# Input projection of a state-space layer: tiles' short products paired, or each behind its long one

## The diff under test

The second copy of the last 64 features and of their weights goes, each tile's product over 64 follows directly upon its product over 128, and the first two tiles wait for both halves of the transposed input.

```diff
-        win_a, win_b = sb("win_a", [P, PROJ], c=a), sb("win_b", [P, PROJ], c=a)
+        win_a, win_b = sb("win_a", [P, PROJ], c=a), sb("win_b", [DB, PROJ], c=a)
...
-        xt_a, xt_b = sb("xt_a", [P, 2, GL], c=a), sb("xt_b", [P, 2, GL], c=a)
+        xt_a, xt_b = sb("xt_a", [P, 2, GL], c=a), sb("xt_b", [DB, 2, GL], c=a)
...
-        n_wa = 16 * 20
+        n_wa = 16 * 19
...
-                (win_a[:, :], A["w_in"][0:P, :]), (win_b[0:DB, :], A["w_in"][P:D, :]), (win_b[DB:P, :], A["w_in"][P:D, :]),
+                (win_a[:, :], A["w_in"][0:P, :]), (win_b[:, :], A["w_in"][P:D, :]),
...
-                        for r in ((0,), (0, DB))[half]:
-                            last = nc.scalar.copy((xt_a, xt_b)[half][r:r + rows, g % 2, :], tp[0:rows, :])
-                        last.then_inc(s_xt, 1)
+                        nc.scalar.copy((xt_a, xt_b)[half][:, g % 2, :], tp[0:rows, :]).then_inc(s_xt, 1)
...
-                        pe.wait_ge(s_xt, 2 * g2 + 1 + m)
+                        pe.wait_ge(s_xt, 2 * g2 + 2)
...
                     mmul(mm[m % 2][:, :], win_a[:, column(m):column(m) + P], xt_a[:, p, :], start=True, stop=False)
-                    if m % 2 == 1:
-                        for n in range(2):
-                            r, c0 = slice(n * DB, (n + 1) * DB), column(m - 1 + n)
-                            mmul(mm[n][:, :], win_b[r, c0:c0 + P], xt_b[r, p, :], start=False, stop=True).then_inc(s_mm, 1)
+                    mmul(mm[m % 2][:, :], win_b[0:DB, column(m):column(m) + P], xt_b[0:DB, p, :], start=False,
+                         stop=True).then_inc(s_mm, 1)
```

## The computation

```python
h = _L0_tok_ref(x, L0_tok_weight)                       # [64, 128, 192]
zxbcdt = feature @ in_proj_w.T                          # feature = layernorm(h); 192 -> 1030
z   = zxbcdt[..., :384]
xBC = zxbcdt[..., 384:1024]
dt  = softplus(zxbcdt[..., -6:] + dt_bias)
xconv = sum(conv_w[:, k] * pad(xBC)[:, k:k + L] for k in range(4)) + conv_b
xBC = silu(xconv)                                       # then the chunked scan, y * silu(z), norm, out_proj
h = h + attention(layernorm(h)); h = h + experts(layernorm(h))
```

## Baseline

| | value |
|---|---|
| median of three runs | 1118.13 us |
| the profiled execution's own time | 1118.16 us |
| its span in the trace | 1116.4 us |
| mean granted TensorE clock | 0.935 of full speed |
| PE busy over the span | 940.0 us (84%) |
| DVE busy | 689.4 us (62%) |
| ACT busy | 580.9 us (52%) |
| chain that ended last | PE 41%, DVE 23%, ACT 12%, issue 12% |

### Its profile

The page is one execution under the profiler, slowest core; times in us unless marked ns, Lnnn a source line. Parts: engine busy times, 40 slices in busy tenths (PEclk is TensorE's granted clock), DMA queues, the critical chain, the costliest instruction groups (busy, mean ns, idle before and its releaser), DMA issues.

```text
span 1116.4 us, 20248 instructions
## 1 busy us (share of the span) xinstructions
PE 940.0 (84%) x5735; PEld 607.8 (54%) x5736; DVE 689.4 (62%) x2019; ACT 580.9 (52%) x1193; POOL 526.1 (47%) x628
## 2 busy tenths in 40 slices
PE   0677988888988998989998636999979999999995
PEld 0233554455544554455546424777657667677774
DVE  2568998999989989899886343676612221222220
ACT  2467886887768787787666213233223323323330
POOL 6214435356354464542425141433377777774462
PEclk9889998999989899899998757999989999999997
DMA  4910010011101111010001012343121222222220
GB/s 95 306 51 15 15 44 30 16 44 44 44 3 44 43 46 36 10 44 29 32 18 43 29 33 61 109 134 105 47 62 43 66 55 58 63 65 67 71 58 22
DMA packets 49996, 61.48 MB, mean 55 GB/s; under 512 B 22524, under 2 KB 41688, under 8 KB 49412
## 3 DMA queue, kind: packets, MB, share of 16 engines
q0 software_dynamic: 16704, 30.54, 9.5%
q1 hardware_dynamic: 28580, 24.93, 7.5%
q10 hardware_dynamic: 4640, 5.13, 1.6%
HBM read 36.24 MB, written 25.92 MB: 56 GB/s over the span
## 4 chain that ended last, share of the span: by engine, by line
PE 41%; DVE 23%; ACT 12%; issue 12%; POOL 6%; DMA 3%; SPq 1%; POOLq 1%; DVEq 0%; ACTq 0%
DVE xbc L1276 10%; PE mm L959 6%; PE cx L1095 5%; PE yb L1095 5%; PE mm L963 4%; PE mm L1083 4%; PE mm L1079 4%; PE sg L1079 3%; PE sg L879 2%; DMA xg<-hr_dram,ids 2%; DVE mix L1296 2%; POOL out_dram L566 2%; ACT xbc L669 2%; ACT rows_s L694 2%; ACT h L641 2%
## 5 line engine op out<-in xcount | busy, mean ns | idle before, releaser
L1276 DVE SCALAR_TENSOR_TENSOR xbc<-mm,cw,xbc 128x508 f32<-128x508 f32 (+2 forms) x240 | 175.2, 741 | 38.5 <-ACT xbc L669 32.9
L959 PE MATMUL mm<-xt_a,win_a 128*128 128x512 f32 x256 | 155.3, 691 | 45.4 <-DVE xbc L1276 35.1
L832 ACT ACTIVATE ht<-mm,b1s 128x256 f32<-128x256 f32 x102 | 44.8, 472 | 228.3 <-PE sg L1083 225.5
L547 POOL DMA_INDIRECT xg<-hr_dram,ids x80 | 78.6, 983 | 103.5 <-DVE res L1574 60.6
L669 ACT ACTIVATE xbc<-mm,cb,cw 128x512 f32<-128x512 f32 x80 | 58.8, 775 | 120.5 <-PE mm L963 120.5
L489 POOL TENSOR_TENSOR ybuf<-ybuf,zs 128x384 f32<-128x384 f32 x64 | 70.2, 1097 | 96.8 <-DVE ybuf L1309 96.8
L566 POOL DMA_INDIRECT out_dram<-osb,ids_s x80 | 82.5, 1031 | 60.8 <-DVE osb L1584 41.8
L1584 DVE TENSOR_TENSOR osb<-cx,res 128x192 f32<-128x192 f32 x40 | 14.3, 357 | 151.0 <-PE cx L1095 149.5
L1079 PE MATMUL mm<-fx_a,w1a_t 128*128 128x256 f32 x240 | 81.6, 423 | 7.7 <-issue 6.4
L1083 PE MATMUL mm<-fx_b,w1b_t 64*128 64x256 f32 x240 | 85.3, 436 | 0.0
L1083 PE MATMUL sg<-fx_b,w1b_t 64*128 64x256 f32 x240 | 85.2, 436 | 0.0
(11 more groups left out here) (230 smaller groups left out, 2051.1 us busy)
## 6 DMA issues: line engine op xcount, KB each, us to landing
hr_dram<-hr SPq DMA_DIRECT2D x16, 768.0 KB
w2s<-in_w2c_dram SPq DMA_DIRECT2D x4, 576.0 KB, 9.3
w2s_u<-in_w2u_dram ACTq DMA_DIRECT2D x4, 576.0 KB
list_c<-fill SPq DMA_DIRECT2D x2, 1032.0 KB, 13.0
list_u<-fill SPq DMA_DIRECT2D x2, 1032.0 KB, 19.3
w1a<-in_w1c_dram SPq DMA_DIRECT2D x4, 384.0 KB, 7.7
w1a_u<-in_w1u_dram ACTq DMA_DIRECT2D x4, 384.0 KB
xg<-hr_dram,ids POOLq DMA_INDIRECT x80
```

The lines of the kernel that those rows point to most:

```text
L547: nc.gpsimd.indirect_dma_start(out=xg[:, v, t, :], out_offset=None, in_=hr_dram[:, :], in_offset=bass.IndirectOffsetOnAxis(ap=ids[:, v, t, ...
L959: mmul(mm[m % 2][:, :], win_a[:, column(m):column(m) + P], xt_a[:, p, :], start=True, stop=False)
L1276: ins = stt(out=dst_[:, :, back:L], in0=src[:, :, 0:L - back], scalar=cw[:, m, TAPS - 1 - back:TAPS - back], in1=dst_[:, :, back:L], op0=A ...
```

## Forecast, written ahead of the run

Stage A was taken as bound by VectorE and TensorE together (DVE 182.97, PE 179.22 of 200 us busy). About 24 us of added products coming through against 17 us of waits saved gave +7 us: 1125 us, range 1102 to 1150.

## Timing with the edit

The edit cost 0.83% of the run time.

| | before | changed |
|---|---|---|
| median of 35 executions each | 1115.84 us | 1126.86 us |
| lowest and highest | 1111.12, 1119.53 | 1114.35, 1137.11 |
| PE busy in the profiled execution | 940.0 us | 1003.4 us |
| DVE busy | 689.4 us | 687.2 us |
| mean granted TensorE clock, profiled execution | 0.935 | 0.956 |

The changed kernel takes 1.0083 times as long as before (95% interval 1.0067 to 1.01), about 9 us. (The medians are over all executions and lie 11 us apart; the ratio leaves the disturbed ones out.) Its executions lie almost three times as far apart. The profiled one took 1115.9 us and is among its fastest, so its trace shows the kernel nearly at its best.

A forecast was written before the change was run, and what follows sets the result against it.

The forecast's parts named there:

- TensorE becomes as full as VectorE: Stage A: unpaired short products add about 1.06 us per pair, 4.2 a turn, 68 over 16 groups; PE at least as full as DVE.
- The earlier starts of the tiles save 17 us: Stage A: a pair's first tile no longer waits for the second; of VectorE's 21.6 us of such waits, 17 go.
- 1.5 us a turn of the new products come through: Dense stretch behind the fourth tile: additions delay side products and step sums; about 1.5 us a turn, 24 us, come through.
- the two terms: Stage A: 24 us of added TensorE products coming through, against 17 us of VectorE waits saved.
- The sum: Stage A: about 1.5 us a turn coming through, 24 us, against 17 saved: +7 us, 1125.
- its rival of 1098 us: Stage A: additions fall wholly into PE's idle time, keeping its clock up; saved waits count, 1118 - 20; faster by over 1%: 0.24.
- the pair of short products that took 1.86 us: Stage A before the change: two products over 64 rows on different array halves, 1.13 us together, 1.86 at the lower clock.

## Looking back

### Why the prediction was right in its number, and what its sum left out

The forecast was 1125 us, 7 us slower than before; measured were 1126.86 us at a ratio of 1.0083, about 9 us slower. The size and the sign held; the chances had leaned by a little to slower by over 1% (0.39 against 0.37 for within 1%), and it came out within. Part of that is luck, as the steps show. The first stage of the kernel is a pipeline whose turns alternate between short ones and long ones, which do the routing as well.

- **TensorE becomes as full as VectorE: right.** Four more products of 1.06 us a turn, 68 us, were forecast; TensorE's busy time grew by 63.4 us (940.0 to 1003.4), and it is busy 198.71 of 200 us in mid-stage, where it was 179.22.
- **The earlier starts of the tiles save 17 us, about 1 us a turn: right where TensorE has room.** VectorE's waits for started tiles fell from 21.6 to 3.1 us between 100 and 600 us. In the changed kernel the odd tiles' short products were left out, which gives TensorE its old load in the new order: short turns at full clock then took 33.17 us, against 34.19 before.
- **1.5 us a turn of the new products come through, by way of the side products and the step sums: right in the short turns.** With all products the short turn is 34.78 us, 1.6 more than with those left out. VectorE, which had no wait for the side products in the list before, waits 12.4 us for them, and ScalarE waits 24.3 us for the step sums instead of 11.5. The net of the two terms is 0.6 us a short turn, where 0.4 was forecast.
- **The sum holds every turn to be alike: here it missed.** The long turns became 0.9 us shorter (36.8 against 37.7), as the clock no longer fell in them, where before each had lost some, mostly 3.4 us. The forecast had this effect only in its rival of 1098 us. Together a short and a long turn take 71.6 us instead of 71.9, so the forecast's two terms do not make the loss: in its fastest executions the changed kernel takes 1114 us, no more than the kernel before (1115.84 in the median).
- **Long stretches at the low clock: not in the sum at all.** One of about 14 us at 1.2 GHz made a turn of 36.8 us last 42.6, one of about 17 us in another trace made it 44.3. That the forecast met the time without them is luck.

One reading of the forecast was off, though nothing hangs on it: the pair of short products that took 1.86 us did not run wholly at the lower clock, which rose while it ran (0.50 up to 326 us, 0.94 from 326 to 328); wholly at the lower clock a pair took 2.08 us.

The main cause of the measured loss: in the first stage TensorE is full, its few low-clock stretches are long, and nearly all of the clock lost in them is paid for in time. Over 31 executions of the changed kernel one us of clock lost went with 0.80 us of time (0.98 over 7 further ones), over 17 of the kernel before with 0.30, and over 12 of a kernel that keeps the short products in pairs but runs the two one after the other with 0.25. Inside single turns it is the same: a turn lost 6.8 us of clock and grew by 5.8, another lost 8.4 and grew by 7.5. The 31 executions lie between 1114 and 1130 us along that line. The changed kernel does not lose more clock than the kernel before (59.5 against 72.4 us in the median), and most of it, about 42 of 49 us in its first trace, goes behind 600 us, where the kernels hardly differ; it loses it in fewer and longer stretches where they count.

What is shown of this: that idle time of TensorE takes up lost clock. With the pairs one after the other, 1.9 us lost made a long turn 0.7 us longer; with one product more a turn, 1.5 us lost made it 1.4 longer. In the trace of the kernel without the odd tiles' short products, a long turn that lost 3.2 us more than another was only 1.0 us longer, while TensorE's idle time in it shrank from 2.8 to 0.9 us; one that lost a further 3.5 us, with the idle time shrinking no further, was a further 3.3 us longer. That it is the order which fills TensorE is shown too: the same products, kept in pairs one after the other, left it 7.7 us idle of 200 from 100 to 300 us instead of 2.1, and the kernel took 1116.25 us, 1.0006 of before. Filling TensorE in the old order, by that one product more a turn, made the kernel 1.09% slower, but this is a weaker proof than it looks: some 8 of 10 us of its loss in mid-stage came from turns that grew at full clock, which those of the changed kernel do not do against the kernel with serial pairs (34.8 and 36.8 us, there 34.7 and 36.8).

How full TensorE is on average does not tell the loss, however. With only half of the tiles unpaired, it was busy 193.39 us of 200, about as much as with serial pairs (192.64), and yet the kernel took 1137.82 us: in five of six long turns the clock fell behind a wait of about 1 us for the routing and stayed low for 17 us, which made a turn of 37.0 us mostly 42.8 long. In the kernel before, stretches behind such waits last 7 us. What remains open is what starts a long stretch and what makes it 7, 14 or 17 us long; so it is also open why each of the two traces of the changed kernel has one in mid-stage, while the trace with serial pairs has none between 60 and 500 us, and why keeping the second copy in the new order gave 1.0153 and not 1.0083.

The Trainium skill, in "TensorE: Matmul & The Clock Gate", Part 3 "Packing small matmuls — row/col tiling", says that products on different row groups of the array run at once. This case agrees: a pair on two halves took 1.13 us, on one half 1.98. The same page of the Trainium skill, Part 1 "What's actually happening", has it that activity releases the throttle. The kernel with serial pairs agrees, with a clock of 1.00 from 100 to 500 us where it was 0.97 and 0.95. Two runs do not follow from how busy the profile shows TensorE: the changed kernel's stretches at 381 and 452 us began with no idle time of it in the timeline, and with half of the tiles unpaired it was busier than before and the clock lower, 0.91.

### What to carry to other kernels

Running two half-height products at once was worth nothing here, because one after the other they fitted into the engine's idle time, and with that filled the clock stayed higher in mid-stage; but an engine driven to 99% has nothing left to catch up with, and nearly all of a disturbance counts. Read such a change from the turns of the pipeline at full clock and at low clock apart, and fit the span against the clock lost over many executions: one trace may be the lucky one, as here. When part of the computation is left out for a test, look whether later stages get other work from it, and compare the stage and not the whole time.

### What the runs showed of the hardware that was not expected

- The clock fell from 2.4 to 1.2 GHz with TensorE shown busy without a gap. Both mid-stage stretches of the changed kernel begin right behind 18 short matmul records of 28 to 32 columns (377.91 and 450.45 us on, the clock low from about 381 and 452), last about 14 and 17 us (6.8 and 8.4 us of clock lost at half speed) and run through long 512-column products at about 2.07 us each. Most turns with the same short matmuls kept the full clock.
- Changes between products over 128 and over 64 rows have a price. A 512-column float32 product over 64 rows took 1.05 us alone between full-height ones and 0.96 in a row of two; with a turn's eight short products apart instead of in twos, the same work took 5.5 us more of TensorE in 200.
- Behind nearly the same wait for the routing the clock stayed low for 7 us (wait 1.13 us, kernel before), for 17 us (1.04, half of the tiles unpaired) or did not fall at all (1.05, the same kernel); the traces do not show what makes the difference.
